# Two-layer conditioned feed-forward: time features summed on TensorE, unit inverses in PSUM, a floor on GpSimd, new load and engine orders

## What was changed

The time features come in as 16 rows of 4 values per batch in place of a copy on all 128 partitions, and four small matrix products with ones add them up; the VectorE sum is gone. The reciprocal of units 0 to 4 is written to PSUM, units 5 to 7 keep the old place and are mixed on GpSimd. The second layer's amplitude is put into its denominators by the floor, so that its mix is a plain product like the first layer's. The normed scaling of layer 1 works with the unnormed maximum and a floor that GpSimd makes (`floor_normed`); the inverse root is used only for the final factor. The fp16 identity moves from VectorE to ScalarE, weight roundings 2 and 3 and the product, additions and floor of the first unit move from VectorE to GpSimd. The second part of the `k` plane is loaded ahead of the second weight matrix, and the first part of the `x` plane behind the constants. The order of the list of each compute engine and of the PSUM banks is new; several PSUM copies change engine. The diff is cut: the bank table and the later parts of the five lists are left out.

```diff
@@ -12,6 +12,7 @@
 F16 = mybir.dt.float16
 
 B, T, C, TD, I = 4, 256, 256, 64, 1024
+TDF = 4
 NTOK = B * T
 NT = NTOK // P
 PER = T // P
@@ -35,23 +36,26 @@
 NUM, DEN = 0, 1
 
 
+MIXED_BY_POOL = (5, 6, 7)
+
 BANKS = (
...
@@ -111,7 +115,7 @@
 
 
         vec_sb = sb("vec_sb", [P, 4, CK])
-        cond_sb = sb("cond_sb", [P, B, TD])
+        cond_sb = sb("cond_sb", [TD // TDF, B, TDF])
         lnw_sb = sb("lnw_sb", [P, I])
         const_sb = sb("const_sb", [P, CK * C + 2 * P])
         had256 = const_sb[:, 0:CK * C].rearrange("p (k n) -> p k n", k=CK)
@@ -123,11 +127,11 @@
         wd = [sb(f"wd{l}", [P, IK, C], BF16) for l in range(2)]
         wsum, wmean, winv, wdq = (sb(n, [P, NW]) for n in ("wsum", "wmean", "winv", "wdq"))
         ones = sb("ones", [P, P])
-        magic16, neg_bias16, neg_magic, neg_half, rms_eps = (sb(n, [P, 1]) for n in
-            ("magic16", "neg_bias16", "neg_magic", "neg_half", "rms_eps"))
+        magic16, neg_bias16, neg_magic, neg_half, half_one = (sb(n, [P, 1]) for n in
+            ("magic16", "neg_bias16", "neg_magic", "neg_half", "half_one"))
         ident16 = sb("ident16", [P, P], F16)
         warm = sb("warm", [P, 1])
-        csum, cexp, amp = (sb(n, [P, B]) for n in ("csum", "cexp", "amp"))
+        cexp, amp, inv_amp = (sb(n, [P, B]) for n in ("cexp", "amp", "inv_amp"))
         wexp = sb("wexp", [P, 2, CK])
         dec0 = sb("dec0", [P, 2, CK])
         scan_gain = sb("scan_gain", [P, 2, CK, B])
@@ -175,6 +179,7 @@
         bank = [ctx.enter_context(nc.psum_tensor(f"bank{n}", [P, HALF], F32)) for n in range(len(BANKS))]
         decay = rate_ps[:, 0:2 * CK * B].rearrange("p (l k b) -> p l k b", l=2, k=CK)
         decay_flat = rate_ps[:, 0:2 * CK * B]
+        inv_ps = rate_ps[:, 64:64 + T].rearrange("p (a t) -> p a t", a=1)
         cexp1, tf, tfh = (rate_ps[:, 16 + B * n:16 + B * (n + 1)] for n in range(3))
 
         def ps_of(what, t, j=0):
...
@@ -256,9 +263,13 @@
         def den_of(u):
             return nd[u % ND][:, DEN]
 
+        def inverse_home(u):
+
+            return dprod[u % 2][:] if u in MIXED_BY_POOL else inv_ps
+
         def inverse_of(u):
 
-            return dprod[u % 2][:].to_broadcast([P, CK, T])
+            return inverse_home(u).to_broadcast([P, CK, T])
 
         part = [slice(0, T), slice(T, NTOK)]
 
@@ -275,11 +286,11 @@
                              w_dram[i].rearrange("(k p) n -> p k n", p=P)).then_inc(w_in[i], 16)
 
             load_plane(k_pl, fT, 0, k_in)
-            load_plane(tx_pl, xT, 0, xt_in)
             load_weight(0)
+            load_plane(k_pl, fT, 1, k_in)
             load_weight(1)
             sp.dma_start(const_sb[:], consts).then_inc(const_in, 16)
-            load_plane(k_pl, fT, 1, k_in)
+            load_plane(tx_pl, xT, 0, xt_in)
             load_plane(tx_pl, xT, 1, xt_in)
             for i in (2, 3, 4):
                 load_weight(i)
@@ -349,7 +360,11 @@
                 pool.wait_ge(sum_den, u + 1)
                 if u >= 1:
                     pool.wait_ge(den_set, u)
-                TS(den_of(u), den_of(u), NO_BOUND, DEN_EPS, ALU.min, ALU.max).then_inc(den_set, 1)
+                if l == 0:
+                    TS(den_of(u), den_of(u), NO_BOUND, DEN_EPS, ALU.min, ALU.max).then_inc(den_set, 1)
+                else:
+                    pool.wait_ge(iamp_set, 1)
+                    TS(den_of(u), den_of(u), DEN_EPS, inv_amp[:, b:b + 1], ALU.max, ALU.mult).then_inc(den_set, 1)
 
             def den_product(l, b):
                 u = unit(l, b)
@@ -373,12 +388,13 @@
                 pool.wait_ge(sx_set, b + 1)
                 TT(num_of(unit(0, b)), num_of(unit(0, b)), of_batch(tx_pl, b), ALU.mult).then_inc(wx_set, 1)
 
-            def mix0(b):
-                pool.wait_ge(wx_set, b + 1)
-                pool.wait_ge(inv_set, unit(0, b) + 1)
+            def mix(l, b):
+                u = unit(l, b)
+                pool.wait_ge(*((wx_set, b + 1) if l == 0 else (cross_set, u + 1)))
+                pool.wait_ge(inv_set, u + 1)
                 if b >= 1:
-                    pool.wait_ge(cond_set[0], b)
-                TT(of_batch(cond_pl[0], b), num_of(unit(0, b)), inverse_of(unit(0, b)), ALU.mult).then_inc(cond_set[0], 1)
+                    pool.wait_ge(cond_set[l], b)
+                TT(of_batch(cond_pl[l], b), num_of(u), inverse_of(u), ALU.mult).then_inc(cond_set[l], 1)
 
 
             def dequant(sc, t, w, at, scaled, set_):
@@ -408,7 +424,14 @@
             def dequant_normed(t):
                 if t >= 2:
                     pool.wait_ge(out_set, t - 1)
-                dequant(sH[t % 2], t, (5, 6), 4, maxH, dqH_set)
+                sc = sH[t % 2]
+                pool.wait_ge(ms_set, t + 1)
+                TT(sc[:, 7:8], sc[:, 1:2], neg_half[:], ALU.pow).then_inc(rms_set, 1)
+                if t == 0:
+                    pool.wait_ge(w_made[5], W_DEQUANT)
+                pool.wait_ge(scH, t + 1)
+                pool.wait_ge(rms_set, t + 1)
+                TS(sc[:, 6:7], sc[:, 4:5], sc[:, 7:8], wdq[:, 5:6], ALU.mult, ALU.mult).then_inc(dqH_set, 1)
 
             def quantise_in1(t):
                 pool.wait_ge(rec1, t + 1)
@@ -430,145 +453,149 @@
                     pool.wait_ge(t4_ready, t - 1)
                 TT(hw[t % 2][:, cols(j)], h1[t % 2][:, cols(j)], lnw_sb[:, cols(j)], ALU.mult).then_inc(hw_set[j], 1)
 
-            def inverse_rms(t):
+
+            def floor_normed(t):
                 pool.wait_ge(sq_set, t + 1)
                 sc = sH[t % 2]
-                TT(sc[:, 1:2], sc[:, 0:1], rms_eps[:], ALU.add).then_inc(ms_set, 1)
+                TS(sc[:, 1:2], sc[:, 0:1], RMS_EPS, EPS * EPS, ALU.add, ALU.mult).then_inc(ms_set, 1)
                 pool.wait_ge(ms_set, t + 1)
-                TT(sc[:, 2:3], sc[:, 1:2], neg_half[:], ALU.pow).then_inc(rms_set, 1)
+                TT(sc[:, 2:3], sc[:, 1:2], half_one[:], ALU.pow).then_inc(floor_set, 1)
 
             def quantise_normed(t):
-                pool.wait_ge(facH, t + 1)
+                pool.wait_ge(recH, t + 1)
                 if t >= 1:
                     pool.wait_ge(qH_set, t)
-                TS(hw[t % 2], hw[t % 2], sH[t % 2][:, 7:8], MAGIC16, ALU.mult, ALU.add).then_inc(qH_set, 1)
+                TS(hw[t % 2], hw[t % 2], sH[t % 2][:, 5:6], MAGIC16, ALU.mult, ALU.add).then_inc(qH_set, 1)
 
             pool.wait_ge(cst_set, 6)
             times_v(0)
+            own_v(0, 0)
+            own_v(1, 0)
+            cut(0, 0, 1)
+            cut(1, 0, 0)
+            add_den(0, 0)
+            floor_den(0, 0)
+            add_num(0, 0)
+            times_v(1)
             scale_x(0)
-            own_v(1, 0)
-            cut(0, 0, 0)
+            den_product(0, 0)
+            with_x(0)
             weight_round(0)
+            add_den(1, 0)
             weight_round(1)
-            den_product(0, 0)
-            cut(1, 0, 1)
-            with_x(0)
+            floor_den(1, 0)
+            cut(0, 1, 0)
+            den_product(1, 0)
+            add_num(1, 0)
+            dequant_in0(0)
+            cross(1, 0)
+            scale_x(1)
+            weight_round(4)
             own_v(0, 1)
-            times_v(1)
-            add_num(1, 0)
             times_v(2)
+            add_den(0, 1)
+            dequant_in0(1)
+            floor_den(0, 1)
+            add_num(0, 1)
+            den_product(0, 1)
+            cross(0, 1)
+            weight_round(3)
+            with_x(1)
+            weight_round(2)
             own_v(1, 1)
-            weight_round(4)
-            add_den(1, 0)
-            dequant_in0(0)
-            floor_den(1, 0)
-            dequant_in0(1)
-            den_product(1, 0)
-            cross(1, 0)
-            times_v(3)
-            cut(1, 1, 0)
-            add_den(0, 1)
-            add_num(0, 1)
-            floor_den(0, 1)
-            scale_x(1)
-            cross(0, 1)
-            den_product(0, 1)
-            with_x(1)
-            scale_x(2)
             add_den(1, 1)
-            mix0(1)
-            scale_x(3)
+            dequant_in0(2)
             floor_den(1, 1)
             add_num(1, 1)
+            dequant_in0(3)
             den_product(1, 1)
             dequant_rotated(0)
+            cross(1, 1)
             add_den(0, 2)
-            dequant_in0(2)
+            scale_x(2)
+            floor_den(0, 2)
             own_v(0, 2)
-            cross(1, 1)
-            floor_den(0, 2)
-            dequant_in0(3)
+            times_v(3)
+            den_product(0, 2)
+            add_num(0, 2)
+            dequant_rotated(1)
             weight_round(5)
-            dequant_rotated(1)
-            add_num(0, 2)
+            cross(0, 2)
+            scale_x(3)
+            with_x(2)
             own_v(1, 2)
-            cross(0, 2)
-            den_product(0, 2)
-            with_x(2)
+            dequant_in1(0)
+            quantise_in1(0)
+            add_num(1, 2)
+            own_v(0, 3)
+            dequant_in0(4)
...
@@ -576,7 +603,7 @@
```

(346 more changed lines are left out.)

539 lines of the change are left out of this document (227 added, 312 removed), and 25 rows, old and new, of the table BANKS.

## The computation

```python
tf = sigmoid(sum(time_emb, axis=-1))[:, None, None]
decay = exp(-exp(w))[None, :] * (0.5 + 0.5 * tf[:, :, 0])
ek = exp(minimum(k, 30)); ekv = ek * v
a = a * decay + ekv_t; b = b * decay + ek_t        # scanned forward and in reverse
euk = exp(minimum(u + k, 30))
num = nf + nb - ekv + euk * v
den = df + db - ek + euk
out = sigmoid(r) * (num / maximum(den, 1e-8)) * (0.8 + 0.2 * tf)
...
# layer 0: activations rotated by a Hadamard transform before 8-bit quantisation, no norm
xq = act_quant(fwht(x)); wq = weight_quant(w)      # wq ternary, scaled by mean |w|
x = x + h_bitlinear(silu(gate) * up, w_down)
# layer 1: no rotation, a weighted RMS norm before the down projection
h = silu(bit_linear(x, w_gate)) * bit_linear(x, w_up)
h = ln_weight * (h * rsqrt(mean(h * h) + 1e-6))
x = x + bit_linear(h, w_down)
```

## Where the time went without the edit

| | |
|---|---|
| time, median of three | 166.11 us (165.83 to 166.15) |
| profiled execution, its time | 165.7 us |
| profiled execution, its span | 163.9 us |
| TensorE busy | 115.2 us (70%) |
| VectorE busy | 146.4 us (89%) |
| ScalarE busy | 129.3 us (79%) |
| GpSimd busy | 109.7 us (67%) |

### Its profile

One profiled execution on the slowest core, in us unless ns is written; L12 is line 12 of the kernel. 1 busy time (PEld: TensorE's weight loads), 2 busy tenths in 40 slices (PEclk: granted clock), 3 DMA queues, 4 the chain that ended last, 5 costly groups with the idle time before them and its releaser, 6 DMA issues.

```text
span 163.9 us, 3020 instructions
## 1 busy us (share of the span) xinstructions
PE 115.2 (70%) x850; PEld 89.2 (54%) x860; DVE 146.4 (89%) x306; ACT 129.3 (79%) x193; POOL 109.7 (67%) x138
## 2 busy tenths in 40 slices
PE   0002016508879867999989999899999999778073
PEld 0002015304469763679865799668779968544062
DVE  0299999999999999999999999999999879989942
ACT  3396999999998699988889998598787486849530
POOL 0068472999999999987997997985333319544500
PEclk9999999999999999999999999999999999999759
DMA  2999999500000000000000000000000000010001
GB/s 52 354 416 407 409 406 333 186 0 0 2 0 6 0 0 0 0 6 0 0 0 4 0 2 4 32 0 34 6 0 0 4 32 0 32 38 2 32 0 64
DMA packets 7041, 11.73 MB, mean 72 GB/s; under 512 B 497, under 2 KB 5233, under 8 KB 7025
## 3 DMA queue, kind: packets, MB, share of 16 engines
q1 hardware_dynamic: 6736, 11.40, 18.6%
q10 hardware_dynamic: 288, 0.14, 0.5%
HBM read 10.49 MB, written 1.05 MB: 70 GB/s over the span
## 4 chain that ended last, share of the span: by engine, by line
DVE 44%; PE 33%; issue 11%; ACT 4%; DMA 4%; POOL 1%; DVEq 1%; ACTq 0%
PE bank L940 16%; PE had_pair L945 9%; PE bank L935 9%; DVE nd L1319 7%; DVE nd L1311 7%; DVE dprod L1349 5%; DMA k_pl<-fT_dram 4%; DVE xk_pl L1373 3%; DVE sH L1505 3%; DVE sF L1432 2%; DVE h L1405 2%; DVE h_both L1485 2%; POOL hw_both L431 1%; DVE s L1386 1%; DVE xk_pl L1295 1%
## 5 line engine op out<-in xcount | busy, mean ns | idle before, releaser
L931 PE MATMUL bank<-wsum,ones 128*128 128x1 f32 x12 | 3.3, 348 | 29.1 <-ACT wg L616 12.2
L431 POOL TENSOR_TENSOR hw_both<-h_both,lnw_sb 128x512 f32<-128x512 f32 x12 | 16.1, 1344 | 9.8 <-DVE h_both L1485 9.8
L1319 DVE TENSOR_TENSOR_SCAN nd<-rate_ps,nd 128x256 f32<-128x256 f32 x32 | 20.2, 667 | 0.0
L931 PEld LDWEIGHTS bank<-wsum,ones 128*128 128x128 f32 x12 | 3.0, 312 | 29.9 <-issue 29.9
L945 PE MATMUL had_pair<-const_sb,hC 128*128 128x128 f32 x128 | 17.2, 278 | 0.4 <-ACT qF L677 0.4
L945 PE MATMUL had_pair<-const_sb,hT 128*128 128x128 f32 x128 | 17.1, 276 | 0.0
L945 PEld LDWEIGHTS had_pair<-const_sb,hC 128*128 128x128 f32 x128 | 15.8, 192 | 1.2 <-issue 0.9
L945 PEld LDWEIGHTS had_pair<-const_sb,hT 128*128 128x128 f32 x128 | 15.8, 192 | 0.7 <-issue 0.4
L1349 DVE RECIPROCAL dprod<-dprod 128x256 f32<-128x256 f32 x8 | 13.9, 1738 | 0.0
L1485 DVE SCALAR_TENSOR_TENSOR h_both<-bank,s,sg 128x512 f32<-128x512 f32 x16 | 11.8, 744 | 1.7 <-PE bank L940 1.3
L320 POOL TENSOR_TENSOR own<-xk_pl,k_pl 128x512 f32<-128x512 f32 x7 | 9.6, 1367 | 4.5 <-DVE xk_pl L1295 2.9
(11 more groups left out here) (133 smaller groups left out, 394.8 us busy)
## 6 DMA issues: line engine op xcount, KB each, us to landing
stage<-w0g_dram SPq DMA_DIRECT2D x1, 1024.0 KB, 8.3
stage<-w0u_dram SPq DMA_DIRECT2D x1, 1024.0 KB, 10.3
stage<-w0d_dram SPq DMA_DIRECT2D x1, 1024.0 KB, 14.8
hw_both<-w1g_dram SPq DMA_DIRECT2D x1, 1024.0 KB, 16.7
h_both<-w1u_dram SPq DMA_DIRECT2D x1, 1024.0 KB, 15.4
x_pl<-x_dram SPq DMA_DIRECT2D x1, 1024.0 KB, 12.9
stage<-w1d_dram SPq DMA_DIRECT2D x1, 1024.0 KB, 5.8
out_dram<-x_pl SPq DMA_DIRECT2D x8, 128.0 KB, 1.7
```

Source lines behind the costliest of these rows:

```text
L431: TT(hw[t % 2][:, cols(j)], h1[t % 2][:, cols(j)], lnw_sb[:, cols(j)], ALU.mult).then_inc(hw_set[j], 1)
L1319: nc.vector.tensor_tensor_scan(rows, decay[:, l, kk, b:b + 1].to_broadcast([P, T]), rows, 0.0, ALU.mult, ALU.add).then_inc(back_set[m], 1)
```

## A guess before measuring

VectorE was taken to bound the first half, TensorE most of the second. A VectorE lead of about 5 us, less 2 for GpSimd, plus perhaps 0.3 in the tail, gave about 3 us off 166.1: 163.0 us, range 159.0 to 166.2.

## Measured

Slower: a run takes 2.3% more time than it did.

The changed kernel takes 169.46 us (median of four runs, 169.35 to 170.87), against 166.07 us before: a ratio of 1.0234, with a 95% interval of 1.0207 to 1.0260. It is slower by 3.4 us. The profiled execution took 169.35 us, its span is 167.5 us.

What follows compares the result with a forecast made beforehand.

Steps and rivals of the forecast that it cites:

- VectorE would get about 5 us ahead before 60 us: On VectorE before 60 us: about 7 us taken off, about 2 us added, so about 5 us ahead.
- the parts that were to make the lead: Off VectorE: fp16 identity 1.58 us, roundings 1.28 and 1.38, first unit's product, additions and floor, cheaper second-layer mix.
- GpSimd would give 2 us of that back: GpSimd, full from 45 us, takes roundings (4 us) and first unit's work (some 4 us), loses some: 2 us off lead.
- the rows' prices: Profile-row prices for work moved to GpSimd: roundings 1.97 us each, first unit's product, additions and floor some 4 us.
- The way to the other side: GpSimd limits 30 to 65 us, scans wait, new TensorE order meets unready tiles: 167.5 us; slower by over 0.2%, chance 0.13.
- the moved sums: First unit's product, additions and floor, moved to GpSimd at some 4 us; VectorE's scans might wait for GpSimd's sums.
- the lead would carry to the end: Time taken from VectorE before about 60 us lets the dense TensorE stretch begin, and so end, earlier.
- the later mixes would gain nothing, because TensorE is the limit there: Later layer 1 mixes save VectorE more, but TensorE is the limit there and VectorE takes extra copies; no gain counted.
- the direction that was forecast: Whole kernel faster than 166.1 us by about 3 us; faster by over 0.2% had chance 0.82.

## Afterwards

### Why the prediction was wrong

**The cause.** One instruction form on GpSimd made the change slower. The second layer's floor, until then a minimum and a maximum at 0.61 us for 128 by 512 values, became a maximum and a multiplication by the inverse amplitude, at 2.0 us: four of them took 8.6 us on an engine that was full. With this step written as two multiplications (0.69 us, the bound left out) and nothing else changed, the kernel took 164.18 us in place of 169.46, and 166.2 for the kernel before. The prediction was 163.0 us.

**Right in part: VectorE would get about 5 us ahead before 60 us.** A unit is one layer of one batch, and VectorE inverts its denominators once. The inversions of units 1, 2 and 4 start 6.7, 4.5 and 6.2 us earlier than before, but that of unit 3, at 57.9 us, only 1.5: there VectorE waited 0.94 us for GpSimd. It stays small, 1.9 us, with the floor as two multiplications, so the floor is not the main reason for that. Of the parts that were to make the lead, only two weight roundings were put back by themselves: with them on VectorE again the inversion of unit 2 came 3.0 us later, and the kernel took 172.40 us in place of 169.46.

**Wrong: GpSimd would give 2 us of that back.** This is the step that failed. It counted the roundings and the first unit's work, at the rows' prices, and put the second layer's floor on GpSimd at nothing. That floor was a new pair of operations without a row, and it stood in the diff. The missing term is 8.6 us less four times 0.61, which is 6.1 us, on GpSimd, which was busy 19.58 of 20 us from 45 to 65 and 28.94 of 30 from 80 to 110. The lead was gone at unit 5 (1.0 us behind), and at unit 7 VectorE stood 2.17 us waiting for GpSimd's product. A second root in each normed tile, another 4.4 us on GpSimd, was put at nothing too; it was not taken back, and what it cost stays open.

**The way to the other side was the right one, but for another reason.** It had GpSimd as the limit between 30 and 65 us through the moved sums, at 167.5 us. GpSimd was the limit, until 113 us, and through the floor. The moved roundings were a gain, as the 172.40 us without the move show; the moved sums were not tried alone.

**Wrong in part: the lead would carry to the end.** It carries only to the last mix. The time from the end of that mix to the end of the span is 51.5 us in the kernel before (112.45 to 163.9) and 54.5 in the changed one (112.97 to 167.5). With the two multiplications the last mix ends 3.3 us earlier than before (109.18), but the stretch behind it is still 54.4 us (to 163.6), in an execution of 165.46 us, the longest of four. The stretch in the kernel before:

```profile
112.40:163.90 51.50, 40.94 (x329) 31.65 (x331) 42.05 (x90) 32.51 (x53) 20.88 (x37) 0.93 0.06 19
```

and in the changed kernel:

```profile
113.00:167.50 54.50, 43.89 (x340) 31.99 (x340) 43.27 (x91) 35.24 (x54) 23.85 (x43) 0.92 0.05 16
```

The new orders leave TensorE more work there. The 2.95 us between the two rows are somewhat too much, because some matrix products are missing from the first trace: with the old orders and the amplitude folded in alone, the same stretch shows 41.74 us. That the work left, 2 to 3 us more, makes the stretch 3 us longer is a reading and was not tried, for TensorE is not full there. Which list leaves it until later was not tried either; moving the maxima of tiles 6 and 7 ahead of the last inversion did not change the time (169.81 us).

**Wrong: the later mixes would gain nothing, because TensorE is the limit there.** The prediction counted the cheaper second-layer mix only before 60 us, at 0.4 us. The kernel before with nothing but the amplitude folded in, through two multiplications, and its old orders kept, took 163.82 us, 2.3 less than before. Its mixes save VectorE 2.5 us, of which 2.3 lie in the two that start at 67.34 and 99.56 us, and the last inversion starts 2.2 us earlier (106.61 in place of 108.83). VectorE was the fullest engine from 80 to 110 us, with 29.50 of 30. The whole change with the two multiplications took 164.18 us, which the intervals do not tell from 163.82. So its gain of 2 us has the direction that was forecast by luck: the fold alone gives as much, and the moved work and the new orders together added nothing that could be measured.

**Not the cause: TensorE's clock.** From 30 to 45 us the changed kernel was granted 0.77 of the full clock on average, where the kernel before had 1.00: from 34 to 38 us it stood at 0.50, the lower of its two levels (1.2 of 2.4 GHz), after TensorE had been idle from 30 to 32. But in the run with the two maxima moved it was granted 1.00 there, and that execution took 169.86 us. The one with the folded amplitude alone was granted 0.66 and took 166.86. And of the four executions of the changed kernel one took 169.35 us at a mean clock of 0.954 and another 169.39 at 0.989.

The 0.61 us of a minimum with a maximum and the 0.69 of two multiplications are the prices of 512 values a partition in one GpSimd instruction; a bound with a multiplication took 1.93 to 2.01. The Trainium skill, GPSIMD Engine Reference, section 3.1 (Elementwise — side-by-side cycle accounting), says that a GpSimd loop of at most two operations for each value is bound by its ports, at 1.03 cycles a value; worked out at the 1.2 GHz of that section, an estimate of 0.44 us for 512 values and the dispatch on top. The two short prices agree with that; the 1.93 to 2.01 us of a bound with a multiplication do not, and the measurement decides.

### What to carry to other kernels

A new pair of operations in one GpSimd instruction is a new instruction: look for a row of that pair, not of the tile, before it is put on a full engine. Two bounds, two multiplications, or an addition and a multiplication cost 0.6 to 0.7 us here and a bound with a multiplication 2.0. And when a change bundles one algebraic step with a new order of all lists, time the step alone in the old order: here that was 163.82 us, and all the other parts together added nothing that could be measured.
